# Two gathers under way in place of three in a graph layer on one core

## The chip, the cores and the metric

The kernel runs on one core of one Trainium2 chip. The time is the device time of one execution in microseconds (us). PE is TensorE, DVE is VectorE, ACT is ScalarE, POOL is GpSimd and SP is SyncE.

## What is computed

A graph layer with a residual and a layer norm: 12,500 nodes of 64 features, 400,000 edges sorted by their destination.

```python
msg = node_feat[src] + edge_feat              # 400,000 x 64
agg = jax.ops.segment_sum(msg, dst, num_segments=node_feat.shape[0])
h = jax.nn.relu(agg @ W1 + b1)
x = _layernorm(x + h @ W2 + b2, axis=-1)
```

## The kernel before

**Chunks.** The edges are cut into 625 chunks of 640: 128 partitions with 5 edges each. A chunk's part of the segment sum is a product on PE: the edges' rows by a one-hot matrix of destinations, which DVE makes (`onehot`, L876). The sums land in `chunk_ps` and DVE adds them into `lists` (L906).

**Two ways to node_feat[src].** The first 440 chunks are "counted". For these the kernel counts how often each source occurs with each destination and multiplies the counts by x: DVE makes two one-hot matrices for each of 622 "slots" (`oh_lo` L937, `oh_key` L941), PE multiplies them into `counted_ps` (L1144), ACT copies the counts (L725), and PE multiplies these by x in three parts (`sums_ps`, L1161). The other 185 chunks are "gathered": POOL fetches x[src] from HBM by indirect DMA into `xmsg`, and PE takes `gmsg` (the edge features) and `xmsg` through the same one-hot matrix (L1126).

**The gathers.** One indirect DMA fetches 128 rows of 64 floats, one for each partition, and so a fifth of a chunk: 185 x 5 = 925 gathers, numbered q = 5k + j. `xmsg` has 5 slots, one for each chunk in work (XSLOTS). Before the first gather of a chunk POOL waits until the chunk five before has been multiplied (semaphore `summed`, L609). Before each gather q it waits until gather q - IN_FLIGHT has landed (L612). Each landing adds 16 to one of IN_FLIGHT semaphores, `landed[q % IN_FLIGHT]`, taken in turn:

```python
            q = k * TILES + j
            if q >= IN_FLIGHT:
                pool.wait_ge(landed[q % IN_FLIGHT], 16 * (q // IN_FLIGHT))
            at, of = t * TILES + j, k * TILES + j
            pool.indirect_dma_start(xmsg[:, at * D:(at + 1) * D], None, x,
                                    bass.IndirectOffsetOnAxis(ap=idx_t[:, of:of + 1], axis=0)
                                    ).then_inc(landed[q % IN_FLIGHT], 16)
```

On the other side PE, before the products of a gathered chunk (`rows_of`, L1111), waits on each of these semaphores for the value that the chunk's last gathers bring:

```python
            last = i * TILES + TILES - 1
            for f in range(IN_FLIGHT):
                pe.wait_ge(landed[f], 16 * ((last - f) // IN_FLIGHT + 1))
```

**The order of the work.** `timeline` (L123) lays out the whole program in slots. It spreads the gathers evenly (PACE, 7.0 us a chunk) and puts the products of two gathered chunks where the plan expects their rows to have landed, some two chunks later. Every engine works off its own list in the order of the slots. POOL's list between the start and the last stage holds the gathers and 42 "record loads" (`load_records`, L623), indirect DMAs too: each brings the edges' records for the next group of slots. A record load waits for DVE's search (`run_at`, L831), and DVE, some slots later in its own list, waits for the record to land (`subtract`, L839) before it makes further slots. SP loads the edge features, 160 KB a chunk, each when the buffer that it fills has been multiplied (L538).

After the last chunk come the two layers and the norm, in 13 blocks (L1178 to L1253, L663), without gathers.

Of the kernel before, what the change touches and what calls it, by code (L numbers as in the profile page):

```python
# [14 lines left out]
FINE = 16  # L15
RARE = 1e-7
PACE = 7.0
IN_FLIGHT = 3

Unit = namedtuple("Unit", "first width nodes block row passes")  # L20
Slot = namedtuple("Slot", "group col n width key_cols pieces")
# [132 lines left out]
def build(nc, x, src, dst, edge_attr, w1, b1, w2, b2, out):  # L154
# [121 lines left out]
    with ExitStack() as ctx:  # L276
# [3 lines left out]
        def sem(name):  # L280
            return ctx.enter_context(nc.semaphore(name))
# [126 lines left out]
        gin = [sem(f"gin{s}") for s in range(GSLOTS)]  # L408
        landed = [sem(f"landed{f}") for f in range(IN_FLIGHT)]
        marked, summed, added = sem("marked"), sem("summed"), sem("added")  # L410
# [163 lines left out]
        def _(pool):  # L574
# [31 lines left out]
            def gather(k, j):  # L606
# [3 lines left out]
# [8 lines that stand above are left out]
# [447 lines left out]
        def _(pe):  # L1065
# [37 lines left out]
            def rows_of(place, kind, i):  # L1103
# [6 lines left out]
# [3 lines that stand above are left out]
                return [gmsg[:, s * TILES * D:(s + 1) * TILES * D], xmsg[:, t * TILES * D:(t + 1) * TILES * D]]  # L1113
# [169 lines left out]
```

## Time and profile before

| | us |
|---|---|
| median of 3 runs | 1438.81 (1431.4 to 1439.89) |
| the profiled execution | 1433.35 |
| its span, first to last instruction | 1431.6 |
| POOL's gathers, first and last start | 22.2 and 1335.6 |

The span is what the views of the profile cut up; the profiled execution's time is 1.75 us above it. The profile was taken in one execution, 5.5 us below the median of the runs. A gather shows on POOL as an instruction of the time in which POOL issues it; the transfer goes on after that, and its end shows as the landing, where something waits for it.

### The profile page before, as it was taken

To read this page: it belongs to the slowest core of one execution; us is meant where nothing else is said; L and a number is where in the kernel's file an instruction comes from. 1 tells how busy PE (TensorE), PEld (TensorE's weight loads), DVE (VectorE), ACT (ScalarE), POOL (GpSimd) and SP (SyncE) were. 2 spreads that over 40 slices of the span, in tenths; PEclk is the share of its full clock that TensorE was granted. 3 is DMA by queue.
4 is the path that set the end of the run, shared out by engine and by line. 5 is a ranking of instruction groups with operands and counts; after the bars stand their busy time and mean duration, and the time that the engine had idled before them with its cause. 6 is when DMAs were issued, how large, how long until landed. Compare 5 with 4: busy or idle time off the path is not lost.

```text
span 1431.6 us, 46133 instructions
## 1 busy us (share of the span) xinstructions
PE 1216.9 (85%) x18752; PEld 1111.3 (78%) x18753; DVE 1212.0 (85%) x2701; ACT 739.3 (52%) x935; POOL 966.2 (67%) x1045
## 2 busy tenths in 40 slices
PE   1258779888789998988889999999999999999994
PEld 1157668777688898888888888988898888988863
DVE  5299889888898899998989988989888999898545
ACT  3544423233345554555555566666666666666342
POOL 5477777767767777777767677776666677666432
PEclk8556687889899898999998999999999999999997
DMA  6634444443444444444443444343334443334422
GB/s 166 150 82 132 123 112 126 113 120 107 114 119 114 111 129 125 109 122 113 117 119 107 115 111 113 104 127 106 104 106 122 111 119 102 106 107 116 91 50 61
DMA packets 150054, 161.06 MB, mean 113 GB/s; under 512 B 42291, under 2 KB 134035, under 8 KB 149507
## 3 DMA queue, kind: packets, MB, share of 16 engines
q1 hardware_dynamic: 118229, 123.61, 29.2%
q0 software_dynamic: 31616, 34.50, 11.8%
q8 instruction: 151, 2.47, 0.7%
q14 instruction: 58, 0.48, 0.1%
HBM read 153.06 MB, written 4.93 MB: 110 GB/s over the span
## 4 chain that ended last, share of the span: by engine, by line
PE 40%; DMA 19%; POOL 15%; issue 13%; DVE 8%; ACT 3%; DVEq 1%; POOLq 0%; SPq 0%; ACTq 0%
PE sums_ps L1161 18%; DMA xmsg<-in_x,idx_t 16%; POOL xmsg L614 14%; PE counted_ps L1144 11%; PE chunk_ps L1126 10%; DVE oh_key L941 3%; ACT counts L725 2%; DVE oh_lo L937 2%; DMA records<-edge_records,run_at 2%; DVE counts L950 1%; POOL x_parts L663 1%; POOL records L623 1%; DVEq L889 1%; DMA lists<-in_src 1%; PE turn_ps L1172 1%
## 5 line engine op out<-in xcount | busy, mean ns | idle before, releaser
L614 POOL DMA_INDIRECT xmsg<-in_x,idx_t x925 | 886.5, 958 | 368.9 <-issue 228.0
L725 ACT CAST counts<-counted_ps 128x784 bf16<-128x784 f32 (+2 forms) x728 | 617.3, 865 | 460.1 <-PE counted_ps L1144 456.3
L1144 PE MATMUL counted_ps<-oh_key,oh_lo 128*128 128x98 bf16 (+1 forms) x5264 | 581.9, 233 | 123.7 <-DVE oh_key L941 82.2
L1161 PE MATMUL sums_ps<-x_parts,counts 128*128 128x193 bf16 (+3 forms) x4900 | 628.6, 254 | 0.7
L1144 PEld LDWEIGHTS counted_ps<-oh_key,oh_lo 128*128 128x128 bf16 x5264 | 385.4, 104 | 178.8 <-DVE oh_key L941 114.1
L937 DVE TENSOR_TENSOR oh_lo<-chunk_ps,tables 128x768 bf16<-128x768 f16 (+3 forms) x622 | 444.1, 714 | 57.9 <-PE counted_ps L1144 46.2
L1161 PEld LDWEIGHTS sums_ps<-x_parts,counts 128*128 128x128 bf16 (+3 forms) x4900 | 456.0, 118 | 4.6 <-issue 3.9
L941 DVE TENSOR_TENSOR oh_key<-chunk_ps,tables 128x1176 bf16<-128x1176 f16 (+2 forms) x622 | 459.5, 739 | 0.0
L1126 PE MATMUL chunk_ps<-onehot,cmsg 128*64 128x16 f32 (+4 forms) x4400 | 167.8, 222 | 5.4 <-DVE lists L906 3.9
L1126 PEld LDWEIGHTS chunk_ps<-onehot,cmsg 128*64 128x64 f32 x4400 | 153.9, 147 | 21.7 <-issue 8.9
L876 DVE TENSOR_TENSOR onehot<-chunk_ps,rel_t 128x480 f32<-128x480 f32 (+6 forms) x313 | 134.7, 472 | 4.9
L906 DVE TENSOR_TENSOR lists<-lists,chunk_ps 64x48 f32 (+6 forms) x625 | 113.4, 181 | 24.0 <-PE chunk_ps L1126 8.6
L700 ACT ACTIVATE tables<-turn_ps,zero 128x512 f16<-128x512 f32 x42 | 28.9, 687 | 134.5 <-PE turn_ps L1096 124.3
L1126 PE MATMUL chunk_ps<-onehot,gmsg 128*64 128x48 f32 (+3 forms) x1850 | 82.6, 242 | 6.0 <-DMA xmsg<-in_x,idx_t 2.5
L1126 PEld LDWEIGHTS chunk_ps<-onehot,gmsg 128*64 128x64 f32 x1850 | 72.4, 156 | 14.0 <-issue 10.7
L1126 PE MATMUL chunk_ps<-onehot,xmsg 128*64 128x48 f32 (+3 forms) x1850 | 80.5, 239 | 0.0
L1126 PEld LDWEIGHTS chunk_ps<-onehot,xmsg 128*64 128x64 f32 x1850 | 72.8, 156 | 0.0
L839 DVE COPY lows<-records 128x128 f16<-128x128 f16 x42 | 8.9, 211 | 63.1 <-DMA records<-edge_records,run_at 63.1
L623 POOL DMA_INDIRECT records<-edge_records,run_at x42 | 39.7, 945 | 29.1 <-issue 18.1
L663 POOL TENSOR_TENSOR x_parts<-x_parts,keys 128x512 f32<-128x512 f32 (+2 forms) x14 | 13.1, 935 | 36.3 <-DVE keys L1053 36.2
L826 DVE TENSOR_SCALAR_CACHE_REDUCE less_b<-most_b,node_t 128x846 bf16<-128x846 int16 (+41 forms) x42 | 35.0, 834 | 2.4 <-issue 2.3
L1095 PE MATMUL turn_ps<-ident,keys 128*128 128x128 f32 x42 | 15.7, 373 | 17.6 <-issue 14.6
(111 smaller groups left out, 446.7 us busy)
## 6 DMA issues: line engine op xcount, KB each, us to landing
cmsg<-in_edge_attr SPq DMA_DIRECT2D x440, 160.0 KB
gmsg<-in_edge_attr SPq DMA_DIRECT2D x185, 160.0 KB
xmsg<-in_x,idx_t POOLq DMA_INDIRECT x925
out_nodes<-x_parts SPq DMA_DIRECT2D x11, 256.0 KB, 2.6
edge_records<-counts SPq DMA_DIRECT2D x1, 1500.0 KB
lists<-in_src SPq DMA_DIRECT2D x1, 1400.0 KB
lists<-in_dst SPq DMA_DIRECT2D x1, 1400.0 KB
records<-edge_records,run_at POOLq DMA_INDIRECT x42
```

The lines of the kernel that those rows point to most:

```text
L614: pool.indirect_dma_start(xmsg[:, at * D:(at + 1) * D], None, x, bass.IndirectOffsetOnAxis(ap=idx_t[:, of:of + 1], axis=0)).then_inc(lande ...
L623: pool.indirect_dma_start(records[g % 2][:, :], None, record_dram, bass.IndirectOffsetOnAxis(ap=run_at[g % 2][:, 0:1], axis=0)).then_inc(r ...
L700: nc.scalar.activation(tables[g % TABLES][:, :, :], turn_ps[:, 0:2 * P].unsqueeze(2).broadcast_to([P, 2 * P, 2]), ACT.Relu, bias=zero[:, 0 ...
L725: nc.scalar.copy(to.rearrange("p h (m n) -> p h m n", m=m), ps.rearrange("p m (n h) -> p h m n", h=HI)).then_inc(unit_kept, 1)
L826: nc.vector.tensor_scalar(less_b[:, 0:b - a], most_b[g % 2][:, 0:b - a], node_t[:, g:g + 1], 0.0, ALU.is_lt, ALU.add, accum_out=found[g % ...
L876: nc.vector.tensor_tensor(onehot[place // 2 % OSLOTS][:, 0:n * w].rearrange("p (j n) -> p j n", j=n), node_ps[:, 0:w].unsqueeze(1).broadca ...
L906: nc.vector.tensor_tensor(to, to, pair_ps[place // 2 % 2][place % 2 * D:(place % 2 + 1) * D, 0:w], ALU.add).then_inc(added, 1)
L937: nc.vector.tensor_tensor(oh_lo[s % RING][:, 0:n * P].rearrange("p (k n o) -> p k n o", k=n, o=2), lo_ps.rearrange("p (n o) -> p n o", o=2 ...
L941: nc.vector.tensor_tensor(oh_key[s % RING][:, 0:n * w].rearrange("p (k n o) -> p k n o", k=n, o=2), key_ps[:, 0:w].rearrange("p (n o) -> p ...
L1126: mm = nc.tensor.matmul(pair_ps[place // 2 % 2][half * D:(half + 1) * D, 0:w], of[:, j * D:(j + 1) * D], onehot[place // 2 % OSLOTS][:, (h ...
L1144: mm = nc.tensor.matmul(unit_ps[u][:, col:col + slot.key_cols], oh_lo[s % RING][:, n * P:(n + 1) * P], oh_key[s % RING][:, n * slot.key_co ...
L1161: mm = nc.tensor.matmul(sums_ps[0:n, 0:XC], counts[b % 2][:, h * P:h * P + n], x_parts[:, h * XC:(h + 1) * XC], start=(h == 0), stop=(h == ...
```

## The change

One constant: the number of gathers under way, and with it the number of semaphores that they take in turn.

```diff
@@ -15,7 +15,7 @@
 FINE = 16
 RARE = 1e-7
 PACE = 7.0
-IN_FLIGHT = 3
+IN_FLIGHT = 2
 
 Unit = namedtuple("Unit", "first width nodes block row passes")
 Slot = namedtuple("Slot", "group col n width key_cols pieces")
```

No engine's instructions move; their waits change. POOL's list at the first gathers of the program, before:

```order
L614 DMA xmsg<-in_x,idx_t 128x64 [waits taken_idx]
L614 DMA xmsg<-in_x,idx_t 128x64 x2
L614 DMA xmsg<-in_x,idx_t 128x64 [waits landed0]
L614 DMA xmsg<-in_x,idx_t 128x64 [waits landed1]
L614 DMA xmsg<-in_x,idx_t 128x64 [waits landed2]
```

and now:

```order
L614 DMA xmsg<-in_x,idx_t 128x64 [waits taken_idx]
L614 DMA xmsg<-in_x,idx_t 128x64
L614 DMA xmsg<-in_x,idx_t 128x64 [waits landed0]
L614 DMA xmsg<-in_x,idx_t 128x64 [waits landed1]
```

Before, three gathers go out ahead of the first wait and each later one waits for the third before it; now two, and for the second before it. The pattern goes on to the last gather. On PE, at the first products of gathered chunks (`gin` tells of the edge features, `marked` of the one-hot matrix), the difference is:

```order
-L1126 MATMUL chunk_ps<-onehot,gmsg 64x40 [waits landed2,landed1,gin1,landed0,gin0,marked,taken_idx,taken_rel]
+L1126 MATMUL chunk_ps<-onehot,gmsg 64x40 [waits landed1,landed0,gin1,gin0,marked,taken_idx,taken_rel]
 L1126 MATMUL chunk_ps<-onehot,gmsg 64x40 x9
 L1126 MATMUL chunk_ps<-onehot,xmsg 64x40 x10
```

PE waits for the same gathers as before, on two semaphores where there were three.

## Rows read from the trace of the kernel before

**Rows 1.** The page: the span, and busy time by engine.
```profile
span 1431.6 us, 46133 instructions
PE 1216.9 (85%) x18752; PEld 1111.3 (78%) x18753; DVE 1212.0 (85%) x2701; ACT 739.3 (52%) x935; POOL 966.2 (67%) x1045
```

**Rows 2.** The page: the chain that ended last, shares by line.
```profile
PE sums_ps L1161 18%; DMA xmsg<-in_x,idx_t 16%; POOL xmsg L614 14%; PE counted_ps L1144 11%; PE chunk_ps L1126 10%; DVE oh_key L941 3%; ACT counts L725 2%; DVE oh_lo L937 2%; DMA records<-edge_records,run_at 2%; DVE counts L950 1%; POOL x_parts L663 1%; POOL records L623 1%; DVEq L889 1%; DMA lists<-in_src 1%; PE turn_ps L1172 1%
```

**Rows 3.** Waits, whole span: us in total, times, longest us.
```profile
POOL xmsg L614 <- DMA xmsg<-in_x,idx_t: 118.0, 187, 7.5
...
DVE lows L839 <- DMA records<-edge_records,run_at: 63.1, 17, 26.0
...
POOL xmsg L614 <- PE chunk_ps L1126: 12.9, 21, 2.0
...
POOL records L623 <- DVE run_at L831: 10.1, 4, 3.3
...
PE chunk_ps L1126 <- DMA xmsg<-in_x,idx_t: 2.5, 6, 0.8
```

**Rows 4.** Line 614, 100 to 1336 us: ns min/median/max, starts; idle us, times.
```profile
L614 POOL DMA_INDIRECT xmsg<-in_x,idx_t x891: 938/944/994, 99.3 to 1335.6; - x179
...
  DMA xmsg<-in_x,idx_t: 97.6, 180
```

**Rows 5.** POOL in order of time, 616 to 624 us: start, us, [idle before].
```profile
616.62 0.94 POOL L623 DMA_INDIRECT records<-edge_records,run_at  x1 [0.30 <-issue]
617.87 0.94 POOL L614 DMA_INDIRECT xmsg<-in_x,idx_t  x1 [0.31 <-issue]
619.12 0.94 POOL L614 DMA_INDIRECT xmsg<-in_x,idx_t  x1 [0.30 <-issue]
620.36 0.95 POOL L614 DMA_INDIRECT xmsg<-in_x,idx_t  x1 [0.30 <-issue]
621.75 0.94 POOL L614 DMA_INDIRECT xmsg<-in_x,idx_t  x1 [0.44 <-DMA xmsg<-in_x,idx_t]
623.15 0.94 POOL L614 DMA_INDIRECT xmsg<-in_x,idx_t  x1 [0.46 <-DMA xmsg<-in_x,idx_t]
```

**Rows 6.** The chain in order of time, in stretches of 100 us: start, us, what.
```profile
108.97 4.14 DMA xmsg<-in_x,idx_t
...
619.12 3.77 DMA xmsg<-in_x,idx_t
622.89 0.26 issue
...
702.65 2.31 DMA xmsg<-in_x,idx_t
705.15 3.62 DMA xmsg<-in_x,idx_t
...
1137.06 4.81 DMA xmsg<-in_x,idx_t
...
1212.70 3.38 DMA xmsg<-in_x,idx_t
...
1351.30 1.39 PE chunk_ps L1126 x20
```

**Rows 7.** Line 623, whole span: ns min/median/max, first and last start.
```profile
L623 POOL DMA_INDIRECT records<-edge_records,run_at x42: 941/946/953, 63.3 to 1314.7; - x42
```

**Rows 8.** Line 614, 0 to 100 us: ns min/median/max, starts; idle us, times.
```profile
L614 POOL DMA_INDIRECT xmsg<-in_x,idx_t x35: 940/944/3973, 22.2 to 99.3; - x35
...
  DMA xmsg<-in_x,idx_t: 20.8, 8
```

**Rows 9.** Busy us by stretch of 100 us, then PE's clock, DMA share, GB/s.
```profile
100.00:200.00 100.00, 79.80 (x1335) 72.27 (x1333) 93.39 (x198) 43.58 (x72) 71.94 (x77) 0.73 0.47 129
...
600.00:700.00 100.00, 89.83 (x1597) 83.50 (x1595) 92.05 (x197) 52.44 (x62) 72.08 (x77) 0.97 0.42 115
```

## The prediction

> **What bounds the kernel now.** I read the page first: a span of 1431.6 us in which PE is busy for 85% and POOL for 67% [rows 1]. The 67% understates POOL, because its pauses between two gathers are not counted as busy. Then the chain that ended last: DMA of the gathers and their issue on POOL make up 16% and 14% of it, beside PE's three lines [rows 2]. Then the waits [rows 3]: POOL stands 118.0 us before 187 gathers until an earlier gather has landed, and only 12.9 us for a buffer that PE gives back. In the other direction PE stands 2.5 us for gathered rows, while DVE stands 63.1 us for the record loads that POOL issues between the gathers. So the two sides run at nearly the same pace, and where they differ it is mostly POOL that is late, felt by DVE through the records and not by PE through the gathers. In some places the sign turns: POOL waits 10.1 us in four places for DVE's run_at.
>
> How fast POOL can go is in the timeline [rows 5]: gathers start 1.25 us apart (0.94 us of issue and a pause of 0.30), and a record load takes a place of its own in that row. From 99.3 to 1335.6 us there are 891 gathers [rows 4], 890 gaps in 1236.3 us; less 40 record loads of 1.25 (42 in all, the first two lie at the start [rows 7]), that is (1236.3 - 50) / 890 = 1.33 us a gap. POOL is within 7% of its own issue pace, so any wait that is added to it lengthens its whole row of work.
>
> The rule that the change touches can be seen at work. The gather of 619.12 landed 3.77 us after its start; then comes 0.26 us of "issue" [rows 6], and the gather of 623.15, the third after it, starts: 619.12 + 3.77 + 0.26 = 623.15 [rows 5]. So with three under way a gather is held when the landing takes more than 3 x 1.25 - 0.26 = 3.49 us. With two it is held from 2 x 1.25 - 0.26 = 2.24 us on. The shortest landing that the chain shows is 2.31 us [rows 6]. Nearly every gather will be held.
>
> **How long a landing takes** (from a gather's start on POOL). No view gives the mean, so I bound it. In the chain read in order from 100 to 1300 us, in stretches of 100, there are 59 landings, the first at 108.97 and the last at 1212.70, from 2.31 to 4.81 us [rows 6]: 17 below 2.6 (mean 2.42), 4 between 3.0 and 3.49, 38 above. The chain picks the late ones, so their share comes from another row: 180 of 891 gathers waited for a landing, 97.6 us in all [rows 4], 0.54 each, of which 0.30 is the ordinary pause. So one in five is late, and a late one takes 3.49 + 0.24 = 3.73 us. The other four lie between 2.31 and 3.49; the 21 chain pieces below 3.49 have a mean of 2.58, and as the chain leaves out the middling ones I take 2.65.
>
> **The change, part by part.** POOL: gather n starts 1.25 us after n-1, or 0.26 us after n-2 has landed, whichever is later. In gaps: each gap is the larger of 1.25 and (landing + 0.26 - the gap before). With 2.65 that is 2.91 less the gap before; with 3.73 it is 3.99 less it. Four ordinary ones and a late one give the cycle 1.25, 1.66, 1.25, 1.66, 2.33: 8.15 us for five, 1.63 a gap. A late landing costs more than half of its length, because the short gap after it cannot go below 1.25.
> - 890 gaps x 1.63 = 1451 us.
> - A record load between two gathers hides part of the wait: the gap over it is 2.50, the next 1.25, together 3.75 against 2 x 1.63 = 3.26. 40 x 0.49 = 20 us. In all 1471 us against 1236 now: +235.
> - Fewer edge loads per us: the DMA engines are busy 0.42 to 0.47 of the time [rows 9] with bytes that stay the same while the span grows by some 16%. If the late share falls in proportion, by 0.86, the gap goes from 1.63 towards 1.455 (no late ones at all) by 0.14 x 0.175 = 0.025: -22 us. Bounds 0 and -50.
> - Start: of the first 35 gathers 8 were held, 20.8 us [rows 8], beside the big loads. Taken as half as much again, +10, between 0 and +21.
> - Last gather: 1335.6 + 235 - 22 + 10 = 1558.6 us.
> - End: now the last chunk's products begin at 1351.30 [rows 6], some 13 us after the last gather can have landed (1335.6 + 2.65). That cushion goes. In the changed kernel they begin at about 1558.6 + 2.65 + 1 = 1562; what follows them stays 1431.6 - 1351.3 = 80.3 us. Span 1642.5 us.
>
> PE: for each of 185 chunks one wait of its sequencer goes (two landed semaphores for three). PE will stand before these waits anyway, so I put it at nothing; uncovered it would be under 0.26 us each, the time from a landing to the start it releases. Behind the held gather POOL queues the later gathers and the record loads, and for these wait DVE's subtract and then every slot; nothing else of POOL's work lies in that stretch. SP's loads follow PE's pace. No instruction changes its place.
>
> The profiled execution took 1433.35 us beside its span of 1431.6 (1.75 around it), and the median of the runs is 5.5 above that. 1642.5 + 1.75 + 5.5 = **1650 us**.
>
> Bounds of the unknown term: were all ordinary landings 3.49, the gap would be 1.90 and the time about 1880; were every landing 2.31, the gap would be 1.285, 890 x 1.285 + 40 x 1.18 = 1191 us, less than POOL takes now, and nothing would be lost. I stay near the 21 pieces' mean.
>
> **Rivals.**
> 1. *Landings shorten as one gather less shares the engines.* With ordinary ones at 2.41 and late ones at 3.3 the cycle is 1.25, 1.42, 1.25, 1.42, 2.14: 1.50 a gap, 1335 + 40 x 0.75 = 1365, +129, +10 for the start, -10 for the cushion, on 1438.8: about 1568. Against it: the gather of 702.65 had landed at 704.96 when that of 705.15, two later, started, so it had one other under way at most, as in the changed kernel, and still took 3.62 us [rows 6]. What delays them is not the third gather.
> 2. *Nothing changes.* All landings come down to about 2.41 or less, the gap is 1.335 and POOL's row is 890 x 1.335 + 40 x 1.08 = 1231 us, as long as now; with the start's +10 about 1440 us. For it: 17 of 59 chain pieces are that short. Against it: the 180 held gathers.
> The Trainium skill (DMA: Bandwidth & Descriptors, "Anatomy of one DMA — SWDGE (gpsimd) path") puts a DMA of this path at about 2.0 us plus its bytes over 436 GB/s; for 32 KB that is an estimate of 2.08 us, below the 2.24 from which a gather is held, and by it this second rival would be the result. The trace here does not agree: no chain piece is under 2.31 us.
> 3. *Faster.* If every landing fell to 2.31, POOL's row would take 1191 us, 45 less than now, and DVE's 63.1 us of waiting for records (26 of them before the first slot, from the start's loads) would shrink by the other 37: some 1400 us. The point from which it decides is a mean gap under 1.33, which needs all landings below 2.41.
> 4. *Slower still, through the clock.* PE waits more, and in a stretch where it was busy for 80% its granted clock was 0.73 of full speed, against 0.97 at 90% [rows 9]. But at 0.73 it did 1335 matmuls in 100 us, and 18752 [rows 1] over 1560 us ask for 1202. At the lower of the clock's two levels, 1.2 GHz of 2.4, a matmul would take 79.80 / 1335 x 0.73 / 0.5 = 0.087 us and all of them 1637 us; with the start and the end, in which PE has little to do, some 1750. That is the point from which PE would bind.
>
> **How the numbers follow.** The forecast has 0.82 (its own range 1590 to 1715, the ordinary landing between 2.5 and 2.9), rival 1 0.08, rival 2 0.04, rival 3 0.01, rival 4 0.05. The 8-in-10 range takes in rival 1's upper part and stops short of rival 4: 1565 to 1725. A measurement of this kernel tells about 1% from no change; faster 0.01, within it 0.04, slower 0.95.
>
> **What would show it.** In the changed profile: gathers of unchanged 0.94 us; most of the 925 held by a landing, over 250 us in total; a mean gap near 1.63 with 1.25 and 1.66 in turn; DVE's wait for records and PE's for gathered rows both up, POOL's for PE and run_at near nothing; the last gather near 1560 and 80 us after it. The step on landings is wrong if the chain's pieces come out all near 2.4, the step on the bound if gaps grow and the end does not follow.

## The result, and the profile after

With two gathers under way the kernel takes 1699.04 us (median of 10 runs, 1690.36 to 1708.7) against 1437.04 before (10 runs): a ratio of 1.183, 95% interval 1.180 to 1.186, or 262 us more. The forecast was 1650 us, so the direction and four fifths of the size came out as worked out, and about 50 us are missing from the sum.

The page of the changed kernel: span and busy time, and the chain's shares by line, which answer to [rows 1, 2].

```profile
span 1691.2 us, 46040 instructions
...
PE 1279.3 (76%) x18752; PEld 1167.3 (69%) x18753; DVE 1217.1 (72%) x2701; ACT 738.1 (44%) x935; POOL 964.5 (57%) x1045
...
DMA xmsg<-in_x,idx_t 53%; POOL xmsg L614 8%; PE sums_ps L1161 6%; PE counted_ps L1144 4%; PE chunk_ps L1126 4%; DMA records<-edge_records,run_at 2%; DVE oh_key L941 1%; DVE oh_lo L937 1%; POOL records L623 1%; DVE counts L950 1%; POOL x_parts L663 1%; ACT counts L725 1%; DMA lists<-in_src 1%; PE counted_ps L1075 0%; PE counted_ps L1178 0%
```

Every engine runs the same work over a longer span. Only PE's busy time grew clearly, by 62 us for the same 18752 matmuls; its mean granted clock was 0.85 of full speed, and 0.90 before. The gathers' transfers, 16% of the chain before, are 53% of it now. The waits (us in total, times, longest), which answer to [rows 3]:

```profile
POOL xmsg L614 <- DMA xmsg<-in_x,idx_t: 507.4, 599, 8.6
DVE lows L839 <- DMA records<-edge_records,run_at: 274.7, 40, 31.1
...
PE chunk_ps L1126 <- DMA xmsg<-in_x,idx_t: 35.2, 12, 6.5
...
POOL xmsg L614 <- PE chunk_ps L1126: 26.3, 23, 3.0
```

POOL's wait for landings grew from 118.0 to 507.4 us. It reaches the other engines mainly by the records: DVE's wait for them grew by 211.6 us, to 40 waits for 42 records, while PE's for gathered rows grew by 32.7. The prediction wanted POOL's wait for PE near nothing; it doubled, from 12.9 to 26.3, and is small beside the rest. Line 614 from 100 us on, which answers to [rows 4]:

```profile
L614 POOL DMA_INDIRECT xmsg<-in_x,idx_t x895: 938/942/3029, 99.8 to 1602.6; - x179
...
  DMA xmsg<-in_x,idx_t: 474.0, 578
```

894 gaps in 1502.8 us, 1.68 each with the record loads, where it was 1.39. The last gather starts at 1602.6 us; the forecast had 1558.6. Of the 49 us by which the span exceeds the forecast, 44 stand in this row of gathers, and so it is there that a term is missing. The chain in order of time shows which (start, us, what):

```profile
704.77 2.49 DMA xmsg<-in_x,idx_t
707.26 0.02 issue
707.28 0.02 POOLq L612
707.30 0.72 issue
708.02 0.94 POOL xmsg L614
708.96 0.30 issue
709.27 2.93 DMA xmsg<-in_x,idx_t
712.20 0.26 issue
712.46 3.17 DMA xmsg<-in_x,idx_t
715.62 0.03 issue
715.65 0.02 POOLq L612
715.67 0.72 issue
716.38 4.24 DMA xmsg<-in_x,idx_t
```

After the landing at 712.20 the next gather starts 0.26 us later, as forecast. After the landings at 707.26 and 715.62 it takes 0.76, and between stands an instruction of POOL's queue at line 612, the wait for the landing. These are the first gathers of their chunks: they have two waits, for the chunk five before (L609) and for the landing (L612). One wait rides on the gather itself; the other is an instruction of its own, and here it is the landing's. When it is the one that ends last, another 0.72 us pass behind it before the gather starts. From 100 us on, 128 of the 178 first gathers whose landing is on record start 0.74 to 0.78 us after that landing.

### The profile page after: what moved, and what is told of

Same layout as the page of the kernel before. It is cut to its first block, busy times and chain, and to the rows that moved or that the text cites. A ratio compares the mean times of both kernels' runs of the same rounds, so it can differ in the third digit from the quotient of the medians.

```text
span 1691.2 us, 46040 instructions
## 1 busy us (share of the span) xinstructions
PE 1279.3 (76%) x18752; PEld 1167.3 (69%) x18753; DVE 1217.1 (72%) x2701; ACT 738.1 (44%) x935; POOL 964.5 (57%) x1045
## 3 DMA queue, kind: packets, MB, share of 16 engines
q8 instruction: 151, 2.47, 0.6%
## 4 chain that ended last, share of the span: by engine, by line
DMA 56%; PE 15%; issue 14%; POOL 9%; DVE 4%; ACT 1%; DVEq 0%; POOLq 0%; SPq 0%; ACTq 0%
DMA xmsg<-in_x,idx_t 53%; POOL xmsg L614 8%; PE sums_ps L1161 6%; PE counted_ps L1144 4%; PE chunk_ps L1126 4%; DMA records<-edge_records,run_at 2%; DVE oh_key L941 1%; DVE oh_lo L937 1%; POOL records L623 1%; DVE counts L950 1%; POOL x_parts L663 1%; ACT counts L725 1%; DMA lists<-in_src 1%; PE counted_ps L1075 0%; PE counted_ps L1178 0%
## 5 line engine op out<-in xcount | busy, mean ns | idle before, releaser
L614 POOL DMA_INDIRECT xmsg<-in_x,idx_t x925 | 884.9, 957 | 652.6 <-DMA xmsg<-in_x,idx_t 507.4
L1144 PE MATMUL counted_ps<-oh_key,oh_lo 128*128 128x98 bf16 (+1 forms) x5264 | 598.4, 238 | 282.5 <-DVE oh_key L941 237.7
L1161 PE MATMUL sums_ps<-x_parts,counts 128*128 128x193 bf16 (+3 forms) x4900 | 660.0, 263 | 0.3
L1144 PEld LDWEIGHTS counted_ps<-oh_key,oh_lo 128*128 128x128 bf16 x5264 | 397.1, 106 | 338.6 <-DVE oh_key L941 269.2
L1161 PEld LDWEIGHTS sums_ps<-x_parts,counts 128*128 128x128 bf16 (+3 forms) x4900 | 479.2, 124 | 6.6 <-issue 3.3
L1126 PE MATMUL chunk_ps<-onehot,cmsg 128*64 128x16 f32 (+4 forms) x4400 | 174.0, 226 | 4.2 <-DVE lists L906 3.2
L1126 PEld LDWEIGHTS chunk_ps<-onehot,cmsg 128*64 128x64 f32 x4400 | 159.8, 152 | 22.1 <-issue 11.7
L1126 PE MATMUL chunk_ps<-onehot,gmsg 128*64 128x48 f32 (+3 forms) x1850 | 91.6, 258 | 39.0 <-DMA xmsg<-in_x,idx_t 35.2
L1126 PEld LDWEIGHTS chunk_ps<-onehot,gmsg 128*64 128x64 f32 x1850 | 81.2, 172 | 48.4 <-issue 44.7
L1126 PE MATMUL chunk_ps<-onehot,xmsg 128*64 128x48 f32 (+3 forms) x1850 | 87.1, 251 | 0.0
L1126 PEld LDWEIGHTS chunk_ps<-onehot,xmsg 128*64 128x64 f32 x1850 | 79.5, 168 | 0.0
```

What stands on the lines that cost most here:

```text
L1126: mm = nc.tensor.matmul(pair_ps[place // 2 % 2][half * D:(half + 1) * D, 0:w], of[:, j * D:(j + 1) * D], onehot[place // 2 % OSLOTS][:, (h ...
L1144: mm = nc.tensor.matmul(unit_ps[u][:, col:col + slot.key_cols], oh_lo[s % RING][:, n * P:(n + 1) * P], oh_key[s % RING][:, n * slot.key_co ...
L1161: mm = nc.tensor.matmul(sums_ps[0:n, 0:XC], counts[b % 2][:, h * P:h * P + n], x_parts[:, h * XC:(h + 1) * XC], start=(h == 0), stop=(h == ...
```

## Experiments

Each is timed against the kernel before on the same chip.

### The two waits in the other order

```diff
                 q = k * TILES + j
-                if j == 0 and k >= XSLOTS:
-                    pool.wait_ge(summed, PLACE["gather", k - XSLOTS] + 1)
                 if q >= IN_FLIGHT:
                     pool.wait_ge(landed[q % IN_FLIGHT], 16 * (q // IN_FLIGHT))
+                if j == 0 and k >= XSLOTS:
+                    pool.wait_ge(summed, PLACE["gather", k - XSLOTS] + 1)
```

> Two gathers under way, with the two waits ahead of a chunk's first gather in the other order: first for the landing, then for the chunk five before. Theory (two waits in a row cost 0.50 us when the landing ends last: the first gather of a chunk starts 0.76 us after the landing, every other one 0.26 us): the 0.76 becomes 0.26, some 140 such starts give back 0.50 us each, and the time falls by 60 to 75 us from 1699 to about 1632. Rival (the first gather of a chunk is late because PE gives the buffer back late): the 0.76 stays or PE's release is named in its place, and the time stays within 15 us of 1699.

Measured: 1657.63 us, ratio 1.156 (1.152 to 1.161), 41 us less than the changed kernel. In this kernel the instruction of its own is the wait for the buffer, and the landing's wait rides on the gather. The chain around a chunk's first gather, the one that starts at 723.60:

```profile
719.50 3.84 DMA xmsg<-in_x,idx_t
723.34 0.26 issue
723.60 0.94 POOL xmsg L614
```

The 0.76 is 0.26. So it is for most: 111 of 179 first gathers start 0.24 to 0.28 us after the landing, and none 0.74 to 0.78. The mechanism is the one named; its size was taken too high. From the landing events of the trace, the mean gap ahead of a chunk's first gather fell from 1.98 to 1.69 us, and the gaps ahead of the other four rose together by 0.06 in the mean. That is the forecast's own rule, a longer gap is followed by a shorter one, and so 0.50 us a held gather come back only in part. The last gather starts at 1564.2 here, 6 us from the forecast's 1558.6.

### Two under way, three semaphores

```diff
+SEMS = 3
...
-                    pool.wait_ge(landed[q % IN_FLIGHT], 16 * (q // IN_FLIGHT))
+                    pool.wait_ge(landed[(q - IN_FLIGHT) % SEMS], 16 * ((q - IN_FLIGHT) // SEMS + 1))
...
-                                        ).then_inc(landed[q % IN_FLIGHT], 16)
+                                        ).then_inc(landed[q % SEMS], 16)
...
-                for f in range(IN_FLIGHT):
-                    pe.wait_ge(landed[f], 16 * ((last - f) // IN_FLIGHT + 1))
+                for f in range(SEMS):
+                    pe.wait_ge(landed[f], 16 * ((last - f) // SEMS + 1))
```

> Each gather waits for the landing of the last but one, as in the changed kernel, but three semaphores are taken in turn, as before. Theory (the wait makes the whole difference, the number of semaphores none): 1699, within 10 us. Rival (a semaphore that is waited for and counted up again in turn with only one other delays the gathers or PE's products): back towards 1437 by more than 20 us.

Measured: 1702.89 us, ratio 1.187 (1.183 to 1.191). The interval overlaps that of the changed kernel, 1.180 to 1.186. The number of semaphores is worth nothing that can be told; the wait for the last but one is the whole change.

### Edge loads of an eighth, with two and with three under way

```diff
-                sp.dma_start(gmsg[:, s * TILES * D:(s + 1) * TILES * D], edge_v[CCH + k]).then_inc(gin[s], 16)
+                n = P if k < GSLOTS else 16
+                sp.dma_start(gmsg[0:n, s * TILES * D:(s + 1) * TILES * D], edge_v[CCH + k][0:n, :]).then_inc(gin[s], 16)
```

and the same for `cmsg`.

> Two gathers under way; all loads of edge features but the first eleven fetch 16 of the 128 partitions, so the sums of the later chunks use stale features in the other 112. Theory (landings beyond 2.4 us are gathers that wait behind the edge loads on the DMA engines): nearly all landings 2.3 to 2.5, gaps near 1.25 and 1.42 in turn, a mean of about 1.40 with the first gathers of chunks, time 1440 to 1480. Rival (the gathers delay one another, or HBM does whatever the loads): landings as in the changed kernel, time over 1620.

> Three gathers under way, with the same loads of 16 partitions: the control. Theory: no gather is held any longer, POOL's row shrinks to its issue pace of 1.25 us, and what is left is the pace of PE and DVE: 1400 to 1425, so that two under way cost 30 to 70 us here in place of 262. Rival: as before, 1437, with two under way still costing over 200.

Measured: 1626.07 us with two under way (ratio 1.133, 1.127 to 1.138) and 1420.54 with three (0.989, 0.985 to 0.994). The queues of the kernel with two show what was taken away (packets, MB, share of 16 engines):

```profile
q0 software_dynamic: 31616, 34.50, 10.1%
q1 hardware_dynamic: 49461, 35.58, 9.3%
q8 instruction: 151, 2.47, 0.6%
```

123.6 MB of direct loads are 35.6, and two under way still cost 205.5 us more than three. So of the 262 us only some 57 go with the loads, and the theory that the late landings are gathers waiting behind edge loads falls as the main cause. The rival had the two times' difference right, over 200 us, and the time with two, over 1620. With three under way the theory's 1400 to 1425 came out, and not the rival's 1437. Of the rival's causes, gathers that delay one another are ruled out below; what HBM does was not tested.

### One gather under way

```diff
-IN_FLIGHT = 2
+IN_FLIGHT = 1
```

> One gather under way. Theory (the landings do not shorten when fewer gathers are under way): mean landing 2.65 to 2.8, a gap of landing + 0.26 and 0.50 more at a chunk's first gather, 3.05 in the mean, 925 of them: 2880 to 3000 us. Rival (gathers delay one another): landings of 2.4 and less, gaps of 2.7, 2550 to 2650 us.

Measured, in a single execution: 2877.02 us, 3 us below the theory's range and far above the rival's. Line 614 of this kernel:

```profile
L614 POOL DMA_INDIRECT xmsg<-in_x,idx_t x925: 938/942/3693, 22.3 to 2789.0; - x185
...
  DMA xmsg<-in_x,idx_t: 1793.8, 906
```

(2789.0 - 22.3) / 924 = 2.99 us a gap. With no other gather under way the mean landing is 2.60 us, as the next section shows: a little under the theory's 2.65 to 2.8, and above both the rival's 2.4 and the 2.24 from which two under way hold a gather.

### What a landing takes, by kernel

No view has the mean, so this table is worked out from the landing events: for each gather from 100 us on, the last count on its semaphore before the gather that waits for it starts, less its own start. Each landing brings 16 counts, some of which are missing from the record. "Held by one" counts landings whose last count comes over 0.5 us after the one before it, among the gathers with 15 or 16 counts on record. "Beside code" are those of them with a packet of queue 8 under way between 1.3 us after the gather's start and the landing.

```
under way, kernel            gathers  mean us  over 3.49  held by one (beside code) of
four                             886     2.95        179        166 (147) of 801
three (before)                   890     2.89        145        137 (128) of 809
two (the change)                 894     2.77         88        116 (111) of 834
one                              906     2.60         52         56  (50) of 906
three, edge loads an eighth      889     2.65         81        149 (144) of 857
two, edge loads an eighth        894     2.62         62        126 (115) of 835
two, PE's code halved            896     2.76         95         77  (66) of 878
```

With the edge loads cut, three under way and two differ by 0.03 us: the gathers hardly delay one another. The loads add 0.24 us to the mean with three under way and 0.15 with two. The late landings that are left are mostly of another kind: 15 of the 16 counts come by about 2.4 us and one comes over half a microsecond later. Most of these lie beside a packet of queue 8, 111 of 116 in the changed kernel; among its other landings 92 of 718 do. That queue has 151 packets of 16 KB in 2.47 MB, each about 1.0 us long. It carries instructions.

### More code on SP

```diff
             for s in range(NS + 1):
+                for _ in range(24):
+                    sp.wait_ge(consts_made, 1)
                 for g in SEARCH_LOAD.get(s, []):
```

> Two gathers under way, and SP passes 24 waits ahead of each of its 623 slots on a semaphore that was counted up long before: work for no engine, but 15,000 instructions more to fetch. Theory (a landing that one of the 16 DMA engines holds back alone, by about 1 us, waits there behind a 16 KB packet of instructions): the 151 such packets become about 210, the landings held by one engine grow in proportion, by a third or more, and with some 40 of them at 0.5 to 1 us the time rises by 15 to 45 us over 1699. Rival (those landings have another cause): their number stays and the time within 8 us of 1699.

Measured: 1712.32 us, ratio 1.191 (1.187 to 1.196). The queues of this kernel:

```profile
q8 instruction: 151, 2.47, 0.6%
q14 instruction: 116, 0.95, 0.2%
```

SP's code does not come by queue 8 but in 8 KB packets by queue 14, which had 58 packets before. The landings held by one are 119, where they were 116. The experiment missed what it aimed at, and its 13 us are not explained.

### Half of PE's code

```diff
-                steps = [[(of, j) for of in parts for j in range(TILES)] for parts in rows]
+                steps = [[(of, j) for of in parts for j in (0, TILES - 1)] for parts in rows]
...
-                for h in range(h0, h1):
+                for h in (h for h in range(h0, h1) if h in (0, HI - 1)):
...
-                nc.vector.tensor_scalar(signs_row[:, 0:1], sums_ps[0:1, 256:257], float(COUNTED), None,
-                                    ALU.not_equal).then_inc(redo_step, 1)
+                nc.vector.tensor_scalar(signs_row[:, 0:1], sums_ps[0:1, 256:257], -1.0, None,
+                                    ALU.is_lt).then_inc(redo_step, 1)
```

> Two gathers under way; PE leaves out three of five products of each chunk and all but the first and last product of the counts with x, half of its instructions (the sums are wrong by that, the count check that would start the long way is set to never), so that its code is half as long; no transfer of data changes. Theory (a landing that one DMA engine holds back alone waits behind a 16 KB packet of PE's code): 151 packets become about 76, the 114 landings held by one engine become 50 to 65, the mean landing falls by about 0.07 us and the time by 25 to 60 us from 1699, to 1640 to 1675. Rival (another cause): 100 to 125 landings held by one engine remain.

Measured: 1669.65 us, ratio 1.161 (1.158 to 1.164). Its queue 8:

```profile
q8 instruction: 75, 1.23, 0.3%
```

So queue 8 carries PE's code. The landings held by one fell from 116 to 77, neither by the half that the theory wanted nor staying as the rival had it, and the mean landing hardly moved, 2.77 to 2.76. The records of packets and counts split these landings further. In the changed kernel the late count of 77 of the 116 comes 1.00 to 1.25 us after the end of a packet of queue 8 (25 of its other landings do); with half the code it is 38 of 77. This group halved with the packets; the other 39 stayed 39, and their cause is open. The time fell into the theory's range, but the 29 us can't be put down to the code: POOL's wait for landings is no shorter (522.3 us, 507.4 in the changed kernel), and its wait for PE's buffers fell from 26.3 to 12.1. That PE's code packets hold back single landings is borne out by place and by number; what that costs the kernel stays open.

### Four under way, and the other order with three and four

```diff
-IN_FLIGHT = 3
+IN_FLIGHT = 4
```

The other two are the kernel before and this one with the waits in the other order, as above.

> Four gathers under way and four semaphores. Theory (before, POOL's waits for landings cost the end a little, and PE and DVE set most of it): no gather is held but after the start, POOL waits for PE and for DVE's search in its place, the time falls by 8 to 25 us from 1437. Rival (the time goes with the gathers' row all the way): the row falls to 1.25 us a gather, 70 us less, and the time to about 1370.

> Three gathers under way as before, with the two waits ahead of a chunk's first gather in the other order. Theory (0.50 us for each of some 35 first gathers that are held by a landing): 17 us of POOL's row at most, and as PE and DVE are close behind, 3 to 15 us less than 1437. Rival (no cost in two waits): within 3 us.

> Four gathers under way and the waits in the other order. Theory: hardly a gather is held any more, so the order of the waits is worth nothing there: the same as four alone within 4 us, 1412 to 1429. Rival (the order is worth something whether a gather is held or not): 10 us or more below four alone.

Measured: four under way 1402.52 us, ratio 0.976 (0.973 to 0.979); three in the other order 1427.73, 0.993 (0.990 to 0.996); four in the other order 1401.15, 0.975 (0.972 to 0.978). The waits with four under way:

```profile
POOL xmsg L614 <- DMA xmsg<-in_x,idx_t: 37.1, 81, 6.2
...
POOL records L623 <- DVE run_at L831: 35.7, 11, 5.0
```

POOL's wait for landings is down from 118.0 to 37.1 us, and its wait for DVE's search is up from 10.1 to 35.7. The gain, 37 us, exceeds the 8 to 25 expected and is half of the rival's 70: the kernel before was held by the gathers for some 35 us, and with four POOL waits about as long for DVE. The order of the waits is worth about 10 us with three under way and nothing that can be told with four; the times with four lie below the 1412 to 1429 expected there, by as much as four alone gained more than expected. Four under way beats both kernels of this document.

## Why the prediction came out as it did

**What bounds the kernel: right.** POOL's row of gathers and records ran so near its own pace that a longer row became a longer kernel. It is felt where the first reading said, through DVE's wait for the records.

**The holding rule: right, with an exception that was missed.** Gap = the larger of 1.25 and (landing + 0.26 - the gap before) is what the traces show for four gathers of five. (By this rule a gather after a long gap is not held: two gaps of five in the prediction's own cycle are 1.25. So its words "nearly every gather will be held" went too far; 578 of 895 waited.) At a chunk's first gather the 0.26 is 0.76, because of the second wait. This is the step that failed, a term that the sum put at nothing: 41 us by the experiment with the other order. The 0.26 had been read from one row [rows 6] and taken for all gathers; the trace of before has such a 0.72 too, behind a landing at 685.60:

```profile
685.62 0.02 POOLq L612
685.64 0.72 issue
```

**The landing: the size near, the cause wrong.** The forecast's cycle amounts to a mean of 0.8 x 2.65 + 0.2 x 3.73 = 2.87 us; before had 2.89. In the changed kernel it fell to 2.77. The forecast let the late share fall only with the density of loads, and so put all late landings down to them. The loads carry the smaller part: without most of them, the landings over 3.49 fall from 145 to 81 with three under way and from 88 to 62 with two. In most of those that are left a single count of the 16 comes late, most often beside a packet of PE's code. The Trainium skill (DMA: Bandwidth & Descriptors, "Queues, rings and completion order") has each DMA engine take turns between queues, a whole packet at a time. The late counts that follow the end of a 16 KB packet by 1.00 to 1.25 us fit that, but no row here tells which engine a packet or a count belongs to.

**The sum.** The forecast's row ended at 1558.6, the one with the other order of waits at 1564.2, the changed kernel's at 1602.6. That the middle one comes so near the forecast is partly luck. The forecast's late share, one in five times 0.86, is 17%; measured it is 88 of 894, or 10%, with a mean of 3.87 us, while the other landings have the mean of 2.65 that was taken. With 10%, half of one in five, the forecast's own sum would give 1.455 + 0.175 / 2 = 1.54 a gap in place of 1.605, some 56 us less. So its cycle of equal ordinary landings was too short by about as much as its late share was too large. Between 2.25 and 3.49 the ordinary ones scatter, and the rule gives nothing back where a gap would fall below 1.25; that this is the whole of it is not shown.

The smaller terms: the cushion at the end and what follows came out 5 us dearer. The last chunk's products begin 7.3 us after the last gather's start where 3.65 were forecast, and 81.35 us follow in place of 80.3:

```profile
1609.85 1.39 PE chunk_ps L1126 x20
```

The effect of the start was taken at 10 us: before, the 35th gather started at 99.3 us, and now at 107.2, some 8 us behind. POOL's wait for landings in the first 100 us was 20.8 us before [rows 8] and is now:

```profile
  DMA xmsg<-in_x,idx_t: 33.4, 21
```

**PE's semaphores: right.** Nothing, as the kernel with three semaphores and two under way shows.

**The rivals.** The first, shorter landings because one gather less shares the engines: the landings did shorten, but the runs with small loads show 0.03 us between three under way and two. The argument that the prediction set against this rival misread its row. The gather of 705.15 had one other under way at its start, but it landed at 708.77, and two more had started by then:

```profile
706.40 0.94 POOL L614 DMA_INDIRECT xmsg<-in_x,idx_t  x1 [0.30 <-PE chunk_ps L1126]
707.65 0.95 POOL L614 DMA_INDIRECT xmsg<-in_x,idx_t  x1 [0.30 <-issue]
```

So its 3.62 us say nothing of two under way, and it is the small loads that settle this rival. The second, no change, and the third, faster, needed all landings near 2.41 or less; even with one gather under way they take 2.60 in the mean. The Trainium skill's fixed cost (DMA: Bandwidth & Descriptors, "Anatomy of one DMA — SWDGE (gpsimd) path"), by which the prediction estimated 2.08 us, does not agree with these traces: the shortest landing of the changed kernel with all its 16 counts on record took 2.25 us. The fourth, PE's clock: it did fall, but PE did not bind. From 600 to 700 us the granted clock was 0.85 of full speed where it had been 0.97, and PE was busy for 79.43 us where it had been for 89.83 [rows 9]:

```profile
600.00:700.00 100.00, 79.43 (x1309) 74.83 (x1306) 77.90 (x166) 44.96 (x53) 59.13 (x63) 0.85 0.37 100
```

## What to carry to other kernels

How many transfers should be under way is read from three numbers of the trace: the time from start to landing, the time from a landing to the start that it releases, and the pace of the issuing engine; here 2.9 + 0.3 over 1.25 asks for three at least. Four hold a gather only where the landing takes more than 4 x 1.25 - 0.26 = 4.74 us, and of the 890 landings of the kernel before 5 did. Where an instruction has two waits, look in the trace which of them is an instruction of its own, and let the one that ends last ride on the instruction; here that gave 41 us of 1699. An engine that is busy for 67% can still set the time, if its work is a row of issues with pauses that its busy time does not count.

## What the runs showed of the hardware that was not expected

- A gather that is held by a separate wait instruction started 0.76 us after the landing; one that carried that wait itself started after 0.26.
- PE's instructions came in 16 KB packets (151; 75 with half of PE's instructions), each about 1.0 us long, and SP's extra ones in 8 KB packets on another queue (58, then 116). Of 116 landings whose last count came over 0.5 us behind the others, 111 lay beside a packet of PE's code.
- Cutting the direct loads from 123.6 to 35.6 MB shortened the mean landing by 0.15 us with two under way, 2.77 to 2.62.
